# Turning the attention probabilities by the DMA crossbar, half a group at a time

**Profiler page.** How to read it: one execution, slowest core, us unless ns; L and a number is a source line. 1 busy time by engine, 2 the same in 40 slices (tenths; PEclk the granted TensorE clock), 3 DMA queues, 4 the chain that set the end, 5 groups by cost and what they waited for, 6 DMA issues and landing times.

```text
span 898.9 us, 13452 instructions
## 1 busy us (share of the span) xinstructions
PE 867.9 (97%) x5030; PEld 503.9 (56%) x5030; DVE 678.0 (75%) x965; ACT 487.8 (54%) x690; POOL 89.1 (10%) x128
## 2 busy tenths in 40 slices
PE   8899999999999999999999999885999999999997
PEld 7555555555555555555555555454677777764553
DVE  3898878787777777777777775599697676679993
ACT  2865655655564565556456553340465455468871
POOL 3988100000000000000000000024000000000000
PEclk9999999999999999999999999998999999999999
DMA  8857565644554554455455420400648565579940
GB/s 336 353 238 267 189 220 205 241 164 172 207 192 172 202 197 164 173 206 193 170 203 198 163 82 1 188 1 1 257 163 330 188 234 189 182 240 340 347 154 24
DMA packets 19186, 174.07 MB, mean 194 GB/s; under 512 B 2768, under 2 KB 2768, under 8 KB 3536
## 3 DMA queue, kind: packets, MB, share of 16 engines
q1 hardware_dynamic: 19152, 173.62, 52.4%
HBM read 173.08 MB, written 0.52 MB: 193 GB/s over the span
## 4 chain that ended last, share of the span: by engine, by line
PE 87%; DVE 7%; ACT 2%; DMA 2%; issue 1%; SPq 1%; DVEq 0%; POOL 0%; ACTq 0%
PE ps L1108 28%; PE ps L1162 28%; PE ps L1287 10%; PE ps L1303 5%; PE ps L1378 5%; PE ps L1117 5%; PE ps L1395 3%; DVE t L889 3%; DVE wl L841 1%; DMA rawT<-ctx_t_dram 1%; ACT wh L566 1%; DMA wraw<-wexp_dram 1%; SPq L328 1%; PE ps L1385 1%; DVE cTl L728 1%
## 5 line engine op out<-in xcount | busy, mean ns | idle before, releaser
L841 DVE SCALAR_TENSOR_TENSOR wl<-wraw,wh 128x2048 f16<-128x2048 f32 (+1 forms) x63 | 134.7, 2150 | 27.2 <-ACT wh L566 27.1
L1162 PE MATMUL ps<-cNh,pTh 128*128 128x512 f16 x392 | 148.6, 379 | 0.0
L1162 PE MATMUL ps<-cNl,pTh 128*128 128x512 f16 x392 | 148.6, 379 | 0.0
L1162 PE MATMUL ps<-cNh,pTl 128*128 128x512 f16 x392 | 148.6, 379 | 0.0
L733 DVE TENSOR_TENSOR cNl<-rawN,cNh 128x1024 f16<-128x1024 f32 x112 | 118.3, 1098 | 26.0 <-ACT cNh L475 26.0
L496 ACT ACTIVATE pTh<-ps 128x512 f16<-128x512 f32 x112 | 54.8, 541 | 137.7 <-PE ps L1117 137.7
L728 DVE TENSOR_TENSOR cTl<-rawT,cTh 128x896 f16<-128x896 f32 x112 | 118.3, 1099 | 5.2 <-ACT cTh L471 4.5
L566 ACT ACTIVATE wh<-wraw 128x2048 f16<-128x2048 f32 x60 | 113.2, 1902 | 10.8 <-PE ps L1162 8.6
L475 ACT ACTIVATE cNh<-rawN 128x1024 f16<-128x1024 f32 x112 | 99.9, 947 | 0.4 <-DMA rawN<-ctx_nat_dram 0.4
L471 ACT ACTIVATE cTh<-rawT 128x896 f16<-128x896 f32 x112 | 97.0, 948 | 1.8 <-DMA rawT<-ctx_t_dram 1.8
L1108 PE MATMUL ps<-cTh,qTh 128*128 128x448 f16 x448 | 93.9, 352 | 1.5 <-DVE cTl L728 1.5
(11 more groups left out here) (213 smaller groups left out, 1164.6 us busy)
## 6 DMA issues: line engine op xcount, KB each, us to landing
wraw<-wexp_dram SPq DMA_DIRECT2D x60, 1024.0 KB, 6.1
rawT<-ctx_t_dram SPq DMA_DIRECT2D x28, 1792.0 KB, 7.4
rawN<-ctx_nat_dram SPq DMA_DIRECT2D x28, 1792.0 KB, 7.3
land<-wmats_dram SPq DMA_DIRECT2D x4, 1024.0 KB, 9.5
wts<-wmats_dram SPq DMA_DIRECT2D x2, 1024.0 KB, 8.9
rawN<-x_dram SPq DMA_DIRECT2D x2, 256.0 KB, 2.7
out_dram<-macc SPq DMA_DIRECT2D x2, 256.0 KB, 2.1
bo_b<-bo_dram SPq DMA_DIRECT2D x1, 256.0 KB, 6.4
```

Source lines behind the costliest of these rows:

```text
L841: last = V.scalar_tensor_tensor(wl[:, par, k, a:b], landing[k][:, a:b], WSC, wh[:, par, k, a:b], ALU.mult, ALU.subtract)
L1162: last = mm(psO[:, b, :], p[:, t, b * P:(b + 1) * P], k[:, par, t], start=(t == 0 and p is pTh and k is cNh), stop=(t == KT - 1 and p is pTl))
```

**Starting point.**

| what | value |
|---|---|
| time, median of 3 | 900.6 us (898.55 to 901.36) |
| span of the profiled execution | 898.9 us |
| TensorE busy | 867.9 us, 97% |
| VectorE busy | 678.0 us, 75% |
| ScalarE busy | 487.8 us, 54% |
| DMA queue q1 | 173.62 MB, 52.4% of 16 engines |

**Reference program.**

```python
kp = k @ Wk.T;  vp = v @ Wv.T + bv;  qp = layernorm(x) @ Wq.T + bq     # k = v = ctx, 25088 x 512
probs = softmax(qp @ kp.T / sqrt(512))                                  # 256 x 25088
x = x + (probs @ vp) @ Wo.T + bo
...                                     # memory convolution, router, 2 shared and 8 routed experts
```

**Change tried.** The probabilities are split into fp16 halves before they are turned: ScalarE computes the exponential twice from PSUM, once into fp16 (`ph`) and once into float32 (`prob`); VectorE subtracts into `pl`. The sync engine issues `dma_start_transpose` from `ph` and `pl` into `pTh` and `pTl`, four of 128 x 896 fp16 a group, in the same queue as the loads. All engines go by token blocks: TensorE runs scores of group n for block b, then the value products of group n-1 for block b. Loads are issued between the two blocks' transposes. The four weight squares that are loaded during the loop come in eight halves, in windows 1 to 8. Eight small matmuls ahead of the loop (`keep_warm(8, 4)`) are gone.

```diff
+        ph = sb("ph", [P, TB, GK], F16, att)
+        pl = sb("pl", [P, TB, GK], F16, att)
...
 # sync engine
+            def turn(n, b):
+                sp.wait_ge(s_ph, 2 * n + b + 1)
+                need(sp, s_PV, 2 * n + b - 1)
+                sp.dma_start_transpose(pTh[:, :, b * P:(b + 1) * P], ph[:, b]).then_inc(s_pT[b], 16)
+                sp.wait_ge(s_pl, 2 * n + b + 1)
+                sp.dma_start_transpose(pTl[:, :, b * P:(b + 1) * P], pl[:, b]).then_inc(s_pT[b], 16)
+            def window(n, par, more_t=True, more_n=True, square=None):
+                turn(n - 1, 1)
+                if more_t:
+                    split_t(n + 1)
+                    load_t(n + 2, par)
+                if more_n:
+                    split_n(n)
+                    load_n(n + 1, 1 - par)
+                if square is not None:
+                    load_square(square)
+                turn(n, 0)
...
 # ScalarE
-            def prob_hi(g, j):
-                a, b = PAIR_TILES[j]
-                act.wait_ge(s_T, PAIRS * g + j + 1)
-                nc.scalar.activation(pTh[:, a:b], psT[:, j % 2, 0:(b - a) * TOK].rearrange("p (a t) -> p a t", t=TOK),
-                                     ACT.Copy).then_inc(s_pth, 1)
+            def softmax(n, par, b):
+                act.wait_ge(s_ref, 4 * n + 2 * b + 2)
+                need(act, s_acc, 2 * n + b - 3)
+                nc.scalar.activation(alpha[:, par, b:b + 1], dm[:, par, b:b + 1], ACT.Exp, scale=SC).then_inc(s_alpha, 1)
+                scores = psS[:, 2 * b:2 * b + 2, 0:HALF]
+                need(act, s_pT[b], 32 * n)
+                nc.scalar.activation(ph[:, b].rearrange("p (h k) -> p h k", h=2), scores, ACT.Exp,
+                                     bias=nb[:, par, b:b + 1], scale=SC).then_inc(s_ph, 1)
+                need(act, s_pl, 2 * n + b - 1)
+                nc.scalar.activation(prob[:, b].rearrange("p (h k) -> p h k", h=2), scores, ACT.Exp,
+                                     bias=nb[:, par, b:b + 1], scale=SC,
+                                     accum_out=rs[:, par, b:b + 1]).then_inc(s_exp, 1)
...
 # VectorE
+            def prob_lo(n, b):
+                dve.wait_ge(s_exp, 2 * n + b + 1)
+                V.tensor_tensor(pl[:, b], prob[:, b], ph[:, b], ALU.subtract).then_inc(s_pl, 1)
+            def window(n, par, more_t=True, square=None, first=False):
+                for b in range(TB):
+                    if b == 1:
+                        accumulate(n - 1, 1 - par, 0)
+                    elif not first:
+                        accumulate(n - 2, par, 1)
+                    if more_t:
+                        for c in (2 * b, 2 * b + 1):
+                            lo_t(n + 1, 1 - par, c)
+                    lo_n(n, par, 2 * b)
+                    reference_max(n, par, b)
+                    lo_n(n, par, 2 * b + 1)
+                    prob_lo(n, b)
+                if square is not None:
+                    square_lo(square)
...
 # TensorE
-            def transposes(g, j):
-                a, b = PAIR_TILES[j]
-                for t in range(a, b):
-                    for q in range(TB):
-                        last = nc.tensor.transpose(psT[:, j % 2, (t - a) * TOK + q * P:(t - a) * TOK + (q + 1) * P],
-                                                   prob[:, q, t * P:(t + 1) * P], ident[:])
-                last.then_inc(s_T, 1)
+            def values(n, par, b):
+                pe.wait_ge(s_hiN, 4 * n + 4)
+                pe.wait_ge(s_loN, 4 * n + 4)
+                need(pe, s_acc, 2 * n + b - 1)
+                pe.wait_ge(s_pT[b], 32 * n + 32)
+                for t in range(KT):
+                    for p, k in ((pTh, cNh), (pTh, cNl), (pTl, cNh)):
+                        last = mm(psO[:, b, :], p[:, t, b * P:(b + 1) * P], k[:, par, t],
+                                  start=(t == 0 and p is pTh and k is cNh), stop=(t == KT - 1 and p is pTl))
+                last.then_inc(s_PV, 1)
+            def window(n, par):
+                pe.wait_ge(s_hiT, 4 * n + 4)
+                pe.wait_ge(s_loT, 4 * n + 4)
+                for b in range(TB):
+                    pe.wait_ge(s_exp, 2 * n + b - 1)
+                    scores(n, par, b)
+                    values(n - 1, 1 - par, b)
```

More of the change, by code:

```diff
@@ L39 @@
 PAIRS = 4
+FIRST = 9
 TAPS = 21
@@ L156, in perceiver_kernel @@
         qTl = sb("qTl", [P, DC, TOK], F16, att)
-        land = sb("land", [P, DC, D], F32, att)
+        land = sb("land", [P, DC // 2, D], F32, att)
         dtap = sb("dtap", [P, P], F32, att)
@@ L194, in perceiver_kernel @@
         psS = ps[:, 0:4, :]
-        psT = ps[:, 4:6, :]
         psO = ps[:, 6:8, :]
@@ L260, in perceiver_kernel @@
         s_ref = sem("s_ref")
-        s_ref0 = sem("s_ref0")
         s_alpha = sem("s_alpha")
         s_exp = sem("s_exp")
-        s_T = sem("s_T")
-        s_pth = sem("s_pth")
-        s_ptl = sem("s_ptl")
+        s_ph = sem("s_ph")
+        s_pl = sem("s_pl")
+        s_pT = [sem(f"s_pT{b}") for b in range(TB)]
         s_PV = sem("s_PV")
@@ L346, in _, with load_square @@
             load_n(0, 0)
+            def load_square(k):
+                need(sp, s_sql, k)
+                c = 2 * (k % 2)
+                sp.dma_start(land[:], wmats[2 + k // 2][:, c:c + 2]).then_inc(s_land, 16)
+            def turn(n, b):
[15 more added lines that the diff above has]
+                turn(n, 0)
             split_t(1)
@@ L353, in _ @@
             load_n(1, 1)
[L354 to L382, removed]
+            turn(0, 0)
+            for n in range(1, NG):
+                window(n, n % 2, more_t=(n < NG - 2), more_n=(n < NG - 1), square=n - 1 if n < FIRST else None)
+            turn(NG - 1, 1)
             def load_piece(expert, k):
@@ L478, in landed @@
                 act.wait_ge(sems[par], (g - par) * 8 + 16)
-            def exponentials(par, b):
-                nc.scalar.activation(prob[:, b].rearrange("p (h k) -> p h k", h=2), psS[:, 2 * b:2 * b + 2, 0:HALF],
-                                     ACT.Exp, bias=nb[:, par, b:b + 1], scale=SC,
-                                     accum_out=rs[:, par, b:b + 1]).then_inc(s_exp, 1)
[L485 to L491, removed]
-            def prob_hi(g, j):
-                a, b = PAIR_TILES[j]
-                act.wait_ge(s_T, PAIRS * g + j + 1)
-                nc.scalar.activation(pTh[:, a:b], psT[:, j % 2, 0:(b - a) * TOK].rearrange("p (a t) -> p a t", t=TOK),
-                                     ACT.Copy).then_inc(s_pth, 1)
+            def softmax(n, par, b):
[9 more added lines that the diff above has]
+                                     bias=nb[:, par, b:b + 1], scale=SC,
+                                     accum_out=rs[:, par, b:b + 1]).then_inc(s_exp, 1)
             root(0)
@@ L520, in _ @@
             for b in range(TB):
[L521 to L527, removed]
-                    act.wait_ge(s_pe, 6)
-                act.wait_ge(s_land, 16 * m + 16)
-                nc.scalar.activation(square(m)[0], land[:], ACT.Copy, scale=WSC).then_inc(s_sqh, 1)
@@ L532, in step @@
[L532 to L562, removed]
+                softmax(0, 0, b)
+            def square_hi(k):
+                if k < 4:
+                    act.wait_ge(s_pe, 6)
+                act.wait_ge(s_land, 16 * k + 16)
+                c = 2 * (k % 2)
+                nc.scalar.activation(square(k // 2)[0][:, c:c + 2], land[:], ACT.Copy, scale=WSC).then_inc(s_sqh, 1)
@@ new lines, in window @@
+            def window(n, par, more_t=True, square=None):
+                for b in range(TB):
+                    if more_t:
+                        if b == 0:
+                            landed(s_rawT, n + 1, 1 - par)
+                            act.wait_ge(s_S, 2 * n)
+                        for c in (2 * b, 2 * b + 1):
+                            hi_t(n + 1, 1 - par, c)
+                    if b == 0:
+                        landed(s_rawN, n, par)
+                        need(act, s_PV, 2 * n - 2)
+                    for j in (2 * b, 2 * b + 1):
+                        hi_n(par, j)
+                    softmax(n, par, b)
+                if square is not None:
+                    square_hi(square)
@@ L564, in split_hi @@
+            for n in range(1, FIRST):
+                window(n, n % 2, square=n - 1)
+            with act.Fori(FIRST // 2, (NG - 4) // 2) as i:
+                window(2 * i + 1, 1)
+                window(2 * i + 2, 0)
+            window(NG - 3, 1)
+            window(NG - 2, 0)
+            window(NG - 1, 1, more_t=False)
             def split_hi(e, par, k):
@@ L733, in lo_n @@
                 V.tensor_tensor(cNl[:, par, a:b], rawN[:, par, a:b], cNh[:, par, a:b], ALU.subtract).then_inc(s_loN, 1)
[L735 to L744, removed]
@@ L746, in prob_lo @@
-            def prob_lo(g, j):
-                a, b = PAIR_TILES[j]
[L748 to L759, removed]
-                if final:
[L761 to L770, removed]
@@ new lines, in reference_max @@
```

(119 more changed lines are left out.)

**Forecast.** TensorE was taken to bound the key loop. Saving 30 to 41 us over 28 groups and giving back 1 to 5 for filling the pipeline: 900.6 - 37 + 3, about 866 us, range 852 to 915.

**After the run.** The kernel now needs 4.5% less time.

The kernel with the change takes 858.9 us (858.0 to 859.7, 4 runs) where the kernel before takes 900.1 us (898.6 to 901.4, 4 runs): a ratio of 0.9545, 95% interval [0.9532, 0.9558], 41 us less. The forecast was 866 us, 852 to 915.

What follows compares the result with a forecast made beforehand.

Steps and rivals of the forecast that it cites:

- TensorE set the pace, and 1.53 us a group was the gain: Key loop: transposes, 1.53 us a group on TensorE's chain, go away; 18.14 us of TensorE remain of 19.67.
- The loop through VectorE and ScalarE: VectorE's program order, each half: reduce, exponentials, subtractions, accumulate, about 9.3 us against TensorE's 9.07; 18.2 to 18.6 a group.
- The filling of the pipeline, 1 to 5 us: Filling the pipeline: the first transposes queue behind loads, which gives back 1 to 5 us of the saving.
- The transposes hidden behind DMA slack: Key loop: transposes have 9 us or more to land; four take 2.5 us of DMA, half the period free.
- strongest way to a slower kernel: Key loop: slow crossbar holds DMA engines 14 us a group; group 24 us, kernel about 1,010; chance of slower 0.23.

**Why the prediction was right, and where its terms were off.**

**TensorE set the pace, and 1.53 us a group was the gain: right.** The forecast read from the chain that ended last that 14 transposes stood between the scores and products of every group of the key loop, in a period of 19.67 us without a gap. After the change the period is 18.14 us. Both directions were tried. With the 14 transposes put back on TensorE into unread banks and everything else of the change kept, the kernel took 895.3 us instead of 858.9. With 10 of the 14 left out of the kernel before from the second group on, in its old order, it took 871.6 us instead of 900.0, where 27 x 1.09 us was to be expected (29.5 us; 28.4 came). The main cause of the 41 us is the 28 x 1.53 = 42.8 us of transposes that left TensorE.

**The loop through VectorE and ScalarE: right that it is there, too long by 0.6 us.** The forecast added up a turn of VectorE's program for half a group, reduce, wait for two exponentials, subtractions, accumulation, to 9.3 us against TensorE's 9.07, and so expected 18.2 to 18.6 us a group and 866 us in all. A turn measured 8.72 us. The parts were taken as durations of records and added; in the timeline most start 0.08 to 0.09 us before the end of the one ahead, and the subtraction of the probabilities cost 1.01 us from start to start, the accumulation 0.79, the value subtraction 1.14. This is the term that was mis-sized: the forecast let the loop save 37 us where 42.8 came, and these 5.8 are most of the 7 us between forecast and measurement. With 8.62 + 8.72 = 17.3 us for the two turns of a group, VectorE fits under TensorE's 18.14.

**The filling of the pipeline, 1 to 5 us: right in size, wrong in cause, and so by luck.** The forecast put it on first transposes that queue behind loads. TensorE did lose 4.1 us in the first nine windows (window n: the scores of group n with the products of group n-1), but because VectorE, which splits the keys and the values, was too slow there. Up to 107 us GpSimd builds diagonal matrices for a later part of the kernel, and beside it VectorE's key subtraction takes 1,189 instead of 1,084 ns, so that windows 3 and 4 take 19.6 and 19.1 us. The weight squares are split in windows 1 to 8 as well (1.13 us of a half square in each, which makes 17.3 + 1.1 = 18.4 us, above 18.14). With GpSimd's work moved behind the tenth group's products the kernel took 854.5 us, 4.4 less: those windows lost 0.6 us instead of 4.1, and 1.1 more were gained ahead of the loop. So the squares alone cost 0.6 us there, and GpSimd's work was the rest. Before the change this was invisible: TensorE's 19.67 us covered it, and with the transposes put back beside the crossbar every window took 19.67 or 19.68 us again. The Trainium skill says, in VectorE: DVE Perf Modes, section Two Vector instructions with no wait between them, that the interface for a second SBUF read is shared with GpSimd. The trace agrees in part: the reduce from PSUM kept its time (1,078 and 1,084 ns) and the key subtraction did not, but the subtraction of the probabilities, also of two SBUF tiles, kept its own (1,093 and 1,092 ns).

**What was not forecast: the ends of the loop.** Before, TensorE did no work of the loop for 2.7 us between the first scores and the first transpose and for 1.4 us in the last group, where an eviction had to come between two sets of transposes. With the change 1.7 us are left at the start and none at the end: 2.4 us gained. The account of the loop is then 42.8 + 2.4 - 4.1 = 41.1 us; the end of its last product moved from 580.43 to 539.43 us, 41.0. That leaves about nothing for the other parts of the change, the eight small matmuls that are gone and the squares loaded by halves, which no run took alone.

**The transposes hidden behind DMA slack: right, but at twice the price.** The forecast gave four crossbar transposes 2.5 us of the DMA engines' time a group, at the rate of the large loads. They take 5.2 us (616.8 us of the DMA engines in the kernel after, 471.0 before, over 28 groups). Ordinary copies of the same bytes in the same 256-byte pieces take 3.6, so 1.1 us of the difference is common to both and 1.6 is the crossbar's. It did not matter: TensorE never waited for a transpose to land, and with copies in place of the crossbar the kernel took 858.5 us. But the share of the DMA engines is 0.82 to 0.87 in the loop. With each transpose issued twice from group 11 on it was 0.98, TensorE was busy 90%, and the kernel took 911.0 us, 1.2% slower than the kernel before. The forecast's strongest way to a slower kernel, a crossbar that fills the DMA engines, described a real limit, but supposed 14 us a group for the transposes; no run shows such a figure, and 5.2 are needed.

The Trainium skill gives 261 GB/s for a DMA transpose with a non-contiguous middle dimension (DMA: Bandwidth & Descriptors, section Latency and other measured facts). Here 229,376 bytes in 1.30 us of all engines are 176 GB/s, so the measurement is below that figure. The same skill says in Advanced Engine Details and Errata, section X-Bar Transpose (TRN2), that transposes are as fast as regular DMAs. In this case they took 1.4 times the engine time of a copy in the same 256-byte pieces.

**What to carry to other kernels.**

When the chain of waits is one engine without gaps, take what leaves it at full value, and then look for the engine that is next in each stretch by itself: here side work (GpSimd's matrices above all, and the splitting of weights) that had been free became the limit for eight of 27 windows, at 4.1 us. A loop between two engines is to be summed from start to start of the records, not from their durations. Moving a transpose to DMA paid here because the DMA engines had room. Price it by a measured transpose and not by the rate of large loads, which gave half of what it took.

**What the runs showed of the hardware.**

- A crossbar transpose of 128 x 896 fp16, SBUF to SBUF, took 1.3 us of all 16 DMA engines (an ordinary copy in the same 256-byte pieces 0.9), landed 3.3 us after its issue (median, up to 10.0 between loads), and kept the issuing queue 1.2 to 1.3 us (median), against 0.6 for the copy and 0.4 to 0.5 for a load of 1,792 KB.
- DMA engine time added up almost exactly: 1.30 us for each of the first 112 transposes, 1.27 for each further one, to a share of 0.98.
- Beside GpSimd's elementwise work VectorE's key subtraction of two SBUF tiles took 1,189 ns instead of 1,084 and the low half of the squares 1,374 instead of 1,221; the reduce from PSUM (1,078 and 1,084) and the subtraction of the probabilities (1,093 and 1,092) kept their times. GpSimd lost more: its scaling of one 128 x 128 tile took 0.37 us, and 2.0 to 2.2 us where VectorE ran a pair of key subtractions.
